# Three seams of a four-block transformer kernel: additions moved in the sign block, value products moved in block 3, a first maximum in another bank in block 2

## The edit

`HOOKS[2]` loses the additions of tokens 2 and 3 (batch 1) behind tile 14; VectorE makes them behind the rest of the last tile instead. `LEADS[3]` loses batch 1's statistics (`ln`, 1), and `FIRST_PLACES[3]` gives new positions to batch 1's `ln`, `lm`, `xt`, `xe` and to its values `v`, `ve` (by their offsets the values stood at 52.3 and 55.3, now at 18.4 and 22.4; the maxima of batch 0 stand at 0 to 31). In block 2 the bank of the first maximum is 5, a gate bank of feed-forward 1, so that it waits for the last reader of that bank, and only the second maximum waits for all additions. `LEADS[2]` gets the read of the first half of batch 0's queries (`qr`, 0, 0) behind tile 17, where it stood at -4.8, behind the feed-forward.

```diff
          {0: [("late", "dt")], 1: [("late", "dd")], 2: [("late", "ot"), ("late", "oe")],
          3: [("late", "wo"), ("late", "wd")], 4: [("late", "wn")], 5: [("statistics", 1), ("root", 1)], 6: [("normal", 1)],
-         7: [("turn", 1), ("halves", 1)], 8: [("extra", 0)], 9: [("add", 0, (0, 1))], 14: [("add", 0, (2, 3))]},
+         7: [("turn", 1), ("halves", 1)], 8: [("extra", 0)], 9: [("add", 0, (0, 1))]},
...
-         17: [("kr", 0, 1), ("kt", 1, 1), ("ke", 1, 1), ("xt", 1), ("xe", 1)],
+         17: [("qr", 0, 0), ("kr", 0, 1), ("kt", 1, 1), ("ke", 1, 1), ("xt", 1), ("xe", 1)],
          18: [("q", 1), ("kk", 1, 2)]},
...
-         13: [("tq", 0), ("qe", 0), ("qw", 0), ("kr", 0, 0)], 14: [("ln", 1)]}}
+         13: [("tq", 0), ("qe", 0), ("qw", 0), ("kr", 0, 0)]}}
...
-RING_A = {0: (5,), 2: (2, 3, 5), 3: (2, 3)}
+RING_A = {0: (5,), 2: (5, 2, 3), 3: (2, 3)}
...
 FIRST_PLACES = {3: {("v", 0, 0): -1.6, ("ve", 0, 0): -1.6, ("v", 0, 1): -1.4, ("ve", 0, 1): -1.4, ("qr", 0, 0): -8,
-                    ("kr", 0, 1): -7, ("qr", 0, 1): -6}}
+                    ("kr", 0, 1): -7, ("qr", 0, 1): -6,
+        ("ln", 1): -6.5, ("lm", 1): 2.3, ("xt", 1): 3.4, ("xe", 1): 3.8,
+        ("v", 1, 0): 18.4, ("ve", 1, 0): 18.8, ("v", 1, 1): 22.4, ("ve", 1, 1): 22.8}}
...
                 if b == 0 and k == 0 and FIRST_MAXIMA[blk]:
                     wait(eng, "f_acc", ACC_DONE[blk] - T // 2)
-                if b == 0 and k == (2 if FIRST_MAXIMA[blk] else 0):
+                if b == 0 and k == 0 and blk == 2:
+                    ff_wait(eng, 1, "f_sw", 2 * TILES[1] - 1)
+                if b == 0 and k == (2 if FIRST_MAXIMA[blk] else 1):
 
                     wait(eng, "f_acc", ACC_DONE[blk])
...
             half_lo(N - 1, (N - 1) % 2)
             if f == 0:
                 lead("maximum0")
+            elif sign:
+                add(eng, 0, (2, 3))
             add(eng, 1)
             w(eng, "f_acc", T)
```

## The computation

```python
x = x + tanh(g_xattn[0]) * L0_xattn(layernorm(x), ctx_2048, mask)
x = x + tanh(g_ffn[0]) * L0_ffn(layernorm(x))          # routed experts
x = x + tanh(g_xattn[1]) * L1_xattn(layernorm(x), ctx_2048, mask)
x = x + tanh(g_ffn[1]) * L1_ffn(layernorm(x))          # routed experts
x = x + tanh(g_xattn[2]) * L2_xattn(layernorm(x), ctx_2048)   # quantized, 16 heads, plain softmax
x = x + tanh(g_ffn[2]) * L2_ffn(layernorm(x))          # sign weights
x = x + tanh(g_xattn[3]) * L3_xattn(layernorm(x), ctx_2048)   # RMS norms, two softmaxes: image and text keys
x = x + tanh(g_ffn[3]) * L3_ffn(layernorm(x))          # routed experts

# L2_ffn
hidden = relu(einsum('bsd,hd->bsh', x, sign(up_weight)) * up_scale)
out = einsum('bsh,dh->bsd', hidden, sign(down_weight)) * down_scale * output_scale
```

## The kernel as it stood

| | |
|---|---|
| time, median of 3 runs | 1067.2 us (1065.48 to 1068.96) |
| profiled execution's own time | 1064.06 us |
| its span | 1062.1 us |
| TensorE matmul busy | 973.1 us (92%) |
| VectorE busy | 725.3 us (68%) |
| ScalarE busy | 583.6 us (55%) |
| GpSimd busy | 411.6 us (39%) |
| chain of waits, share of the span | PE 70%, DVE 15%, ACT 5%, issue 3%, DMA 3%, POOL 3% |

### One profiled run, no edit

One profiled execution on the slowest core, in us unless ns is written; L12 is line 12 of the kernel. 1 busy time (PEld: TensorE's weight loads), 2 busy tenths in 40 slices (PEclk: granted clock), 3 DMA queues, 4 the chain that ended last, 5 costly groups with the idle time before them and its releaser, 6 DMA issues.

```text
span 1062.1 us, 18037 instructions
## 1 busy us (share of the span) xinstructions
PE 973.1 (92%) x6408; PEld 740.9 (70%) x6408; DVE 725.3 (68%) x1635; ACT 583.6 (55%) x1129; POOL 411.6 (39%) x536
## 2 busy tenths in 40 slices
PE   3799889899999999799999887899999999999998
PEld 2556547787888888565664785556555588888887
DVE  6567775758888658688986779777665366545444
ACT  3688865454545554156667552465556645545553
POOL 6525413345425445514213234532210244445442
PEclk9899989999999999989999998999999999999999
DMA  6956905465540567934621657662411434555553
GB/s 180 264 96 149 192 12 172 129 183 152 163 131 7 146 168 189 205 86 103 144 38 53 139 147 139 95 140 73 94 35 48 108 120 136 162 156 175 151 158 105
DMA packets 82067, 136.54 MB, mean 129 GB/s; under 512 B 11565, under 2 KB 40518, under 8 KB 79546
## 3 DMA queue, kind: packets, MB, share of 16 engines
q1 hardware_dynamic: 71034, 101.93, 32.8%
q0 software_dynamic: 10944, 33.45, 18.4%
HBM read 113.41 MB, written 22.97 MB: 128 GB/s over the span
## 4 chain that ended last, share of the span: by engine, by line
PE 70%; DVE 15%; ACT 5%; issue 3%; DMA 3%; POOL 3%; SPq 0%; DVEq 0%; ACTq 0%; POOLq 0%
PE psum L651 44%; PE psum L958 8%; PE psum L918 6%; PE psum L932 5%; ACT probs L1104 2%; DVE nmx L1422 1%; DVE nmx L1419 1%; PE psum L877 1%; DVE nmx L1420 1%; PE psum L759 1%; DMA weights_out<-combine 1%; DVE probs L1513 1%; DVE ff_hl L2089 1%; DMA queries<-queries_out 1%; DMA ff_w<-weights_out 1%
## 5 line engine op out<-in xcount | busy, mean ns | idle before, releaser
L1106 ACT ACTIVATE probs<-psum 128x512 f32<-128x512 f32 x256 | 144.4, 597 | 79.7 <-PE psum L918 76.0
L651 PE MATMUL psum<-ff_xh,ff_wh 128*128 128x512 f32 x424 | 170.7, 403 | 5.2 <-POOL ff_wl L2025 4.4
L918 PE MATMUL psum<-queries,keys 128*128 128x512 f32 x384 | 156.8, 439 | 11.5 <-ACT probs L1104 6.5
L651 PE MATMUL psum<-ff_xh,ff_wl 128*128 128x512 f32 x392 | 154.0, 393 | 0.0
L2025 POOL TENSOR_TENSOR ff_wl<-ff_raw,ff_wh 128x512 fp32r<-128x512 f32 x89 | 115.1, 1293 | 94.7 <-ACT ff_wh L1954 94.7
L651 PE MATMUL psum<-ff_wh,ff_hh 128*128 128x256 f32 x456 | 128.6, 286 | 9.7 <-DVE ff_hl L2089 9.6
L651 PE MATMUL psum<-ff_wh,ff_hl 128*128 128x256 f32 x456 | 128.3, 285 | 0.0
L932 PE MATMUL psum<-keys,queries 128*128 128x512 f32 x256 | 114.4, 463 | 15.1 <-DVE nmx L1420 5.5
L2074 DVE TENSOR_TENSOR psum<-ff_s,psum 128x512 f32<-128x512 f32 x98 | 68.2, 696 | 82.8 <-PE psum L651 81.6
L2030 POOL TENSOR_TENSOR ff_wl<-ff_raw,ff_wh 128x256 fp32r<-128x256 f32 x89 | 66.9, 752 | 123.3 <-ACT ff_wh L1962 123.2
L958 PE MATMUL psum<-probs,values 128*32 128x256 f32 x1664 | 111.7, 391 | 3.2 <-DVE probs L1513 3.0
(11 more groups left out here) (276 smaller groups left out, 2165.0 us busy)
## 6 DMA issues: line engine op xcount, KB each, us to landing
ff_w<-weights_out SPq DMA_DIRECT2D x94, 256.0 KB
ff_raw<-in_ff SPq DMA_DIRECT2D x89, 256.0 KB, 4.1
ff_raw<-in_ff SPq DMA_DIRECT2D x102, 128.0 KB, 2.1
keys_out<-keys_turned SPq DMA_DIRECT2D x24, 512.0 KB, 3.8
keys<-keys_out POOLq DMA_DIRECT2D x48, 256.0 KB, 5.1
queries_out<-queries_turned SPq DMA_DIRECT2D x24, 256.0 KB, 3.4
keys<-keys_out POOLq DMA_DIRECT2D x48, 128.0 KB, 5.4
queries<-queries_out POOLq DMA_DIRECT2D x32, 192.0 KB, 6.0
```

Source lines behind the costliest of these rows:

```text
L651: last = eng.matmul(dst, lhs[i](k), rhs[j](k), start=start and n == 0, stop=stop and n == groups * len(pairs) - 1, skip_group_check=True)
L918: then(eng.matmul(dst, kst[buf(c)][:, pair, kt * P:(kt + 1) * P], qst[buf(c)][:, :, pair, :], start=True, stop=True, skip_group_check=True ...
L1106: ins = eng.activation(dst, src, ACT.Exp, scale=SCALE)
```

## Expected

The prediction took the kernel as bound by TensorE (92% busy), with other engines deciding at three seams. Sign block 0, block 3 -3.0 and block 2 +2.0 gave -1.0, with the gate bank -1.2 us: 1066.0 us, range 1060 to 1072 us.

## On the chip

The edit cost 0.54% of the run time.

The changed kernel takes 1072.28 us (median of 9 runs, 1068.17 to 1077.08) against 1066.69 us before (median of 9, 1062.76 to 1068.96): 5.6 us more, a ratio of 1.0054 with a 95% interval of 1.0036 to 1.0072. The profiled execution took 1071.15 us.

A forecast was written before the change was run, and what follows sets the result against it.

The forecast's parts named there:

- strongest case for the other side: Block 2: queries still land at 428, GpSimd's split stalls TensorE 7 us more, and the kernel takes 1071 us.
- when the queries land: Block 2's early read: without the key read competing, queries land at some 424, split done at 429.5, loss about 2.0 us.
- its own terms: Block 2: split at 429.5 against 422.7, TensorE slack about 2.9 us, first maximum some 1.7 us to win back.
- the first maximum's bank: Block 2: first maximum in a gate bank saves VectorE at most 0.7 us; the sum moves from -1.0 to -1.2 us.
- The sign block: Sign block's end: moved additions free about 3.0 us, only part arrives; normalization among maxima takes back 1 to 2 us; counted 0.
- the values: Block 3: batch 1's two value products, 35 matmuls or 4.2 us, move into TensorE's idle time; 3.0 us saved.

## Review

### Why the prediction was wrong

The prediction had the kernel at 1066.0 us, 1.2 us faster, and the measured time is 5.6 us slower. Its strongest case for the other side, at 1071 us, is what happened.

**The main cause.** The first read of batch 0's queries was moved from behind feed-forward 1 to behind its tile 17, ahead of a read of keys and ahead of GpSimd's split of tile 19's weights into a high part and a rest. This read may only start when the queries have landed in memory, and GpSimd took up nothing else in the meantime. It stood idle for 8.76 us, split tile 19 at 432.35 instead of 421.40 us, and TensorE waited 7.11 us for that split. With this one line undone the kernel took 1065.56 us, against 1065.17 for the kernel before; with this line alone in the kernel before it took 1072.02 us.

**The step that failed: when the queries land.** The prediction saw this wait and its place in line, but priced it by a guess: without the keys' read competing, the queries would land at "some 424" us, the split would be done at 429.5, and the loss would be 2.0 us. They landed at about 428.1, the read was issued at 428.36, and the split was done at 433.62. The kernel before had shown the write issued at 416.4 and GpSimd released at 432.15, 15.7 us later; with the keys' read out of the way it was 11.1 us in the changed kernel, not the 7.6 us that the guess amounts to. This is 3.4 us of the miss, once the 0.9 us by which the whole trace runs later are taken off. Putting the keys' read first, beside the write, made it 16.6 us, the TensorE wait 10.7 us and the kernel 1076.57 us.

The Trainium skill, page "DMA: Bandwidth & Descriptors", section "Anatomy of one DMA — SWDGE (gpsimd) path", states that the DMA engines do not wait on semaphores and that any such wait happens on the issuing sequencer before dispatch. By that rule a transfer whose source is not ready costs its issuer everything behind it; the trace agrees, with 8.76 us of idle GpSimd ahead of the issue and a split that needed nothing of the queries behind it.

**A term that was missing: the clock.** Behind its idle 7.11 us TensorE ran at a granted clock of 0.62 between 434 and 440 us, at its lower level of 1.2 GHz for most of it: 512-column matmuls started 0.43 us apart instead of 0.23. From the first matmul of tile 19's gate product to the end of feed-forward 1's additions the changed kernel took 12.3 us (433.67 to 445.99), the kernel before 10.0 us (425.46 to 435.49). The whole difference lies in the first 18 matmuls (5.1 us instead of 2.8); from there on both took 7.2 us. This is 2.3 us that the prediction did not count.

It adds up. Tile 19's gate product started 7.3 us later (433.67 against 425.46, less 0.9), the slower work behind it cost 2.3 us, and 1.8 us came back because block 2's first maximum (VectorE's first maximum over a row of scores) now starts 0.64 us behind the additions instead of 2.43 us. Together that is 7.8 us, by which the first maximum came later. The prediction had 1.8 us here: a loss of 2.0 less 0.2 for the new bank. Of the 6.0 us between, 3.4 are the late landing and 2.3 the clock. The rest is small: its own terms (6.8 us of delay, less 2.9 of slack and 1.7 to win back) make 2.2 us and not 2.0, and the bank brought nothing that shows.

**Not shown: the first maximum's bank.** Moving the first maximum to a bank that comes free earlier was to save at most 0.7 us. Without the early read its interval was 0.7 us shorter, but the bank is not shown to be the reason. TensorE's first scores started 5.2 us after GpSimd began to read the queries, and 5.3 us with the old bank: they waited for the queries either way, and what came earlier was the start of this read. With the early read, the first maximum stood 0.64 us behind the additions with the old bank and with the new one. The 1.8 us won back there are the early read's own, and the prediction had them at 1.7. The bank alone in the kernel before was not run.

**The sign block: counted 0, and some 2 us were lost.** In the sign block (feed-forward 2, with sign weights) moving four additions behind the last tile was to take about 3.0 us off the path to the last addition, and next to none of it was to arrive. From the rest of the turned queries to the end of the last addition it took 9.6 us (636.41 to 646.03) instead of 12.6 (627.23 to 639.82). But block 3's first maximum came only 0.2 us earlier. The additions did not hold it: they had all ended at 646.03, and TensorE stood idle for 3.98 us from 646.40 on. The read of the queries began 1.3 us earlier in this interval, but from its start to the first scores it took 9.0 us (641.40 to 650.38) instead of 8.1 (633.56 to 641.70). The profile names no releaser there; that it is the landing of queries and keys is inferred from these times.

Between block 3's first maximum and the second half of batch 0's maxima 2.1 us were lost, where the prediction put 1 to 2 us. The trace shows a wait of VectorE for TensorE of 1.85 us behind the second maximum (0.56 us there before) and batch 1's normalization, 0.76 us, now among the maxima. How the 2.1 us divide between the two was not tried. So this seam cost 1.9 us where the prediction counted 0. With the additions in their old place the two intervals sum to 47.2 and 48.2 us in two traces, with them moved to 48.6 to 51.1 us in four. The two groups lie apart, but by as little as 0.3 us, so the loss is likely and its size stays open.

**What held: the values.** Moving batch 1's two value products out of TensorE's full stretch into VectorE's was to save 3.0 us. Between batch 0's last maxima and the statistics ahead of feed-forward 3 the changed kernel has 122.1 us and the kernel before 124.9, 2.9 us less; with nothing but the values moved back it was 124.75 against 121.89 us. In the time of the whole kernel the effect is below what these runs resolve: 1065.56 us with the values moved and 1066.9 us with them back, both without the early read.

By the traces, then, block 2 cost 7.8 us, the sign block 1.9 us, and the values gave 2.9 us: 6.8 us in all, against 5.6 us between the medians.

### What to carry to other kernels

A transfer moved forward must be checked twice: is its source ready there, and what else does its issuing engine owe behind it? Read in the trace when what the transfer waits for lands. If that is later than the next instruction that a busy engine needs, the move costs that difference (7.3 us here), and the slower clock behind the gap on top (2.3 us here). A path made shorter at the end of a stage brings nothing while the next stage's first step waits for something else: look at what ends that wait before counting the gain. And a gain of 0.7 us in one interval of one trace is no proof of the edit that was meant to bring it: look at what the first step waits for in both traces.

### What the runs showed of the hardware

The writes of the queries, 256 KB each, landed in a few us in the median over the kernel (queries_out, 3.4 us before and 2.9 us after). In the chain of the changed kernel one took 10.8 us, behind one group of GpSimd's reads of keys and beside the writes of the next keys. It released its waiter 16.6 us after its issue with another 768 KB of such reads beside it. A median over the page is no price for one transfer.

VectorE's normalization of two token tiles (`xn<-x,mv,rstd`, twice 128x256) took 2.16 us in the kernel before at 639.86 us, where GpSimd's memset ran from 639.88 to 643.92, and 0.76 us in the changed kernel at 655.23 us, where GpSimd's memset had ended at 654.10. The other traces repeat it: 2.16 us beside the memset with the early read alone, 0.73 us away from it in the three others. The Trainium skill, page "SBUF — State Buffer", section "Who interferes with whom", states that VectorE's two-port modes and GpSimd share a pair of ports that one of them holds for a whole instruction; the trace agrees as far as these durations go, and no run here varied it alone.
